# Another order of a pass on SyncE and VectorE in a two-layer graph network, with row numbers read into registers first

## The diff under test

SyncE reads the four row numbers of the windows into registers at the start of its pass. After `load_sums` it loads the first half of the next edges, then (in layer 0) the second half, then stores the four windows; in layer 1 the second half of the edges comes behind the stores. Loading and storing the split edge features comes behind the stores, where it stood before them. VectorE adds the tile's halves in the second supertile of a pass, where it was the first; the reciprocal square root follows in the third and fourth, and `node_shift` moves to the first supertile of the next pass, with `node_norm` on ScalarE. The clearing of layer 1's `acc` goes from SyncE's queue to ScalarE's.

```diff
@@ -870,10 +870,12 @@
     else:
         sp.dma_start(query[:, h, :], query_t[:, e0]).then_inc(e.edge_in[h], 16)
 
-def store_sums(i, j):
+def window_start(i, j):
+    return sp.value_load(base_sb[0:1, bass.ds(QUAD * i + j, 1)], min_val=0, max_val=NPAD - WIN)
+
+def store_sums(i, j, start):
 
     before = 2 * (j // 2) + j % 2 - 2 if j >= 2 else j + 2
-    start = sp.value_load(base_sb[0:1, bass.ds(QUAD * i + j, 1)], min_val=0, max_val=NPAD - WIN)
     to = acc[n][j % 2, bass.ds(start, WIN), :]
     waits_alone(sp, e.sum_done, i + 1, 1)
     waits_alone(sp, e.sum_out[before], 16 * (i + 1) if j >= 2 else 16 * i, 16)
@@ -910,11 +912,6 @@
         sp.wait_ge(e.added, t + 1)
         sp.dma_start(out[tile_rows(t), :], x1_tile(t)).then_inc(e.tile_out, 16)
 
-def zero_next(t):
-    if n == 0:
-        sp.dma_start(acc[1][:, tile_rows(t), :].rearrange("h p f -> p h f"),
-                     zero[0:TR, :].unsqueeze(1).broadcast_to([TR, 2, F])).then_inc(sums_zero1, 16)
-
 def edges_first():
     if n == 0:
         load_split(0)
@@ -927,22 +924,24 @@
         store_split(1)
 
 def quad(i):
+    more_edges = not isinstance(i, int) or (i + 1) * QUAD + 2 < NSUP
+    if within(i - 1, 0, NQUAD):
+        starts = [window_start(i - 1, j) for j in range(QUAD)]
     if within(i - LAG, 0, NTILE):
         windows_stored(i - LAG)
         load_sums(i - LAG)
-    if within(i + 1, 0, NQUAD):
-        load_edges(i + 1, 0)
-        if not isinstance(i, int) or (i + 1) * QUAD + 2 < NSUP:
-            load_edges(i + 1, 1)
+    load_edges(i + 1, 0)
+    if n == 0 and more_edges:
+        load_edges(i + 1, 1)
+    if within(i - 1, 0, NQUAD):
+        for j in range(QUAD):
+            store_sums(i - 1, j, starts[j])
+    if n == 1 and more_edges:
+        load_edges(i + 1, 1)
     if n == 0 and within(i + 3, 0, NQUAD):
         load_split(i + 3)
     if n == 0 and within(i + 2, 0, NQUAD):
         store_split(i + 2)
-    if within(i - 1, 0, NQUAD):
-        for j in range(QUAD):
-            store_sums(i - 1, j)
-    if within(i - LAG, 0, NTILE):
-        zero_next(i - LAG)
     if within(i - LAG - 1, 0, NTILE):
         store_tile(i - LAG - 1)
 
@@ -951,17 +950,17 @@
 
 def drain():
     last = NTILE - 1
+    starts = [window_start(NQUAD - 2, j) for j in range(QUAD)]
+    last_starts = [window_start(NQUAD - 1, j) for j in range(LAST)]
     windows_stored(last - 2)
     load_sums(last - 2)
     for j in range(QUAD):
-        store_sums(NQUAD - 2, j)
+        store_sums(NQUAD - 2, j, starts[j])
     store_tile(last - 3)
     windows_stored(last - 1)
     load_sums(last - 1)
     for j in range(LAST):
-        store_sums(NQUAD - 1, j)
-    for t in range(last - 2, last + 1):
-        zero_next(t)
+        store_sums(NQUAD - 1, j, last_starts[j])
     windows_stored(last)
     load_sums(last)
     for t in range(last - 2, last + 1):
...
@@ -995,14 +993,8 @@
 
 layers = [layer(L0), layer(L1)]
 
-def zero_rest():
-    for h in range(2):
-        sp.dma_start(acc[1][h, TAIL0:ROWS, :].rearrange("(p k) f -> p k f", k=3),
-                     zero[0:(ROWS - TAIL0) // 3, :].unsqueeze(1).broadcast_to([(ROWS - TAIL0) // 3, 3, F])).then_inc(sums_zero1, 16)
-
 with sp.If(is_windowed(sp)):
     layers[0][0]()
-    zero_rest()
     layers[0][1]()
     layers[1][0]()
     layers[0][2]()
...
@@ -1270,6 +1261,10 @@
         wait_for(act, e.sum_out[j], 16 * i)
     act.activation(sums[:, :], sums_ps(), ACT.Copy).then_inc(e.sum_done, 1)
 
+def zero_next(t):
+    act.dma_start(acc[1][:, tile_rows(t), :].rearrange("h p f -> p h f"),
+                  zero[0:TR, :].unsqueeze(1).broadcast_to([TR, 2, F])).then_inc(sums_zero1, 16)
+
 def node_norm(t):
     act.wait_ge(n_shift, t + 1)
     wait_for(act, n_hT_ps, t)
@@ -1295,8 +1290,10 @@
     silu(g + 2, j % 2)
 if n == 0 and j < 2 and within(i + 2, 0, NQUAD):
     (split_high, split_middle)[j](i + 2)
-if n == 0 and j == 3 and within(i - LAG, 0, NTILE):
-    node_norm(i - LAG)
+if n == 0 and j == 0 and within(i - LAG - 1, 0, NTILE):
+    node_norm(i - LAG - 1)
+if n == 0 and j == 3 and within(i - LAG - 1, 0, NTILE):
+    zero_next(i - LAG - 1)
 if n == 0 and j in (1, 2) and within(i - LAG - 1, 0, NTILE):
     pack(g, j % 2, lambda: (node_transposed_out, node_row)[j - 1](i - LAG - 1))
 else:
...
@@ -1374,6 +1375,10 @@
 
 act.dma_start(z1[:, :], z_flat[0:TAIL0].rearrange("(t p) -> p t", p=TR)).then_inc(z1_in, 16)
 act.dma_start(X1[:, :].rearrange("p (t f) -> p t f", f=F), xs[0:TAIL0, :].rearrange("(t p) f -> p t f", p=TR)).then_inc(x1_in, 16)
+for h in range(2):
+    rest = (ROWS - TAIL0) // 3
+    act.dma_start(acc[1][h, TAIL0:ROWS, :].rearrange("(p k) f -> p k f", k=3),
+                  zero[0:rest, :].unsqueeze(1).broadcast_to([rest, 3, F])).then_inc(sums_zero1, 16)
 layers = [layer(L0), layer(L1)]
 with act.If(is_windowed(act)):
     layers[0][0]()
@@ -1486,36 +1491,36 @@
 
 def quad(i):
     t = i - LAG
-    node = n == 0 and within(t, 0, NTILE)
-    node_before = n == 0 and within(t - 2, 0, NTILE)
+    now = within(t, 0, NTILE)
+    node = n == 0 and now
     for j in range(QUAD):
         g = QUAD * i + j
         if n == 0 and j in (1, 2) and within(i + 2, 0, NQUAD):
             (split_remainder, split_low)[j - 1](i + 2)
-        if within(t, 0, NTILE) and j == 0:
+        if n == 0 and j == 0 and within(t - 1, 0, NTILE):
+            node_shift(t - 1)
+        if now and j == 1:
             add_half(t, 0)
-        if node and j in (1, 2):
-            node_rstd(t, 4 * j - 4)
-        if node_before and j == 3:
+        if node and j >= 2:
+            node_rstd(t, 4 * j - 8)
+        select(i + (j + 1) // QUAD, (j + 1) % QUAD)
+        if n == 0 and j == 0 and within(t - 2, 0, NTILE):
             node_skip(t - 2)
-        if node and j == 3:
-            node_shift(t)
-        select(i + (j + 1) // QUAD, (j + 1) % QUAD)
-        if within(t, 0, NTILE) and j == 0:
+        if now and j == 1:
             add_half(t, 1)
-        if node and j in (1, 2):
-            node_rstd(t, 4 * j - 3)
+        if node and j >= 2:
+            node_rstd(t, 4 * j - 7)
         multiply(i, j)
-        if node and j == 0:
+        if node and j == 1:
             node_stats(t)
-        if node and j in (1, 2):
-            node_rstd(t, 4 * j - 2)
+        if node and j >= 2:
+            node_rstd(t, 4 * j - 6)
         if within(g + QUAD, 0, NSUP):
             indices(g + QUAD, j)
-        if node and j == 0:
+        if node and j == 1:
             node_moments(t)
-        if node and j in (1, 2):
-            node_rstd(t, 4 * j - 1)
+        if node and j >= 2:
+            node_rstd(t, 4 * j - 5)
         scale(g + 1, (j + 1) % QUAD)
 
 def first_indices():
...
```

More of the change, by code:

```diff
@@ L1320, in windowed @@
                                 if n == 0:
+                                    node_norm(t - 3)
                                     node_transposed_out(t - 3)
@@ L1329, in windowed @@
                                 if n == 0:
+                                    for u in range(t - 3, t + 1):
+                                        zero_next(u)
                                     node_norm(t - 1)
@@ L1362, in tile @@
                             def tile(t):
+                                zero_next(t)
                                 node_norm(t)
@@ L1538, in drain @@
                                 if n == 0:
+                                    node_shift(t - 3)
                                     node_skip(t - 4)
```

## The computation

```python
def layer(x, ...):                               # cut to one layer; the second differs in its weights
    h = jnp.maximum(_layernorm(x, axis=-1), 0.0)
    h0, h1 = projected(h)                        # per node: the table that is gathered from
    w = silu(edge_attr_12 @ W_fc1) @ W_fc2       # layer 0; layer 1: w = edge_attr_64 @ tp_weight
    e0, e1 = h0[src], h1[src]
    mid = products(w, e0, e1, edge_attr_4)
    sums = jax.ops.segment_sum(mid, dst, num_segments=N)
    return x + skip(h) + projected_out(sums)
```

## Baseline

| what | value |
|---|---|
| time, median of 3 (lowest to highest) | 3266.42 us (3264.18 to 3267.52) |
| the profiled execution: time, span | 3260.72 us, 3259.1 us |
| granted TensorE clock, mean over the span | 0.838 of full |
| PE busy | 2423.1 us (74%) |
| GpSimd (POOL) busy | 1667.0 us (51%) |
| VectorE (DVE) busy | 1508.0 us (46%) |
| ScalarE (ACT) busy | 1257.3 us (39%) |
| VectorE waiting for `accin` from `acc`, layer 0 and layer 1 | 315.1 us and 548.8 us |

### One profiled run, no edit

The page is one execution under the profiler, slowest core; times in us unless marked ns, Lnnn a source line. Parts: engine busy times, 40 slices in busy tenths (PEclk is TensorE's granted clock), DMA queues, the critical chain, the costliest instruction groups (busy, mean ns, idle before and its releaser), DMA issues.

```text
span 3259.1 us, 76054 instructions
## 1 busy us (share of the span) xinstructions
PE 2423.1 (74%) x20252; PEld 1703.8 (52%) x20252; DVE 1508.0 (46%) x5133; ACT 1257.3 (39%) x6585; POOL 1667.0 (51%) x1719
## 2 busy tenths in 40 slices
PE   7867888888887888887786767767676676766766
PEld 5645556565555556565554444444444444444444
DVE  3445555555555555555454434444343443434443
ACT  3334444444444444444343333333333333333333
POOL 3165555555555555555364545445454444544543
PEclk9978888888888888888788887888888888887888
DMA  6453333333333333333232222222222222222222
GB/s 178 130 135 94 91 92 91 91 92 90 91 92 90 92 92 92 92 92 92 64 86 68 68 71 65 69 67 70 69 66 70 67 69 69 66 72 67 69 67 54
DMA packets 268829, 272.26 MB, mean 84 GB/s; under 512 B 88528, under 2 KB 230985, under 8 KB 268655
## 3 DMA queue, kind: packets, MB, share of 16 engines
q0 software_dynamic: 82976, 147.77, 18.3%
q1 hardware_dynamic: 173223, 119.90, 13.3%
q10 hardware_dynamic: 12584, 4.04, 0.6%
HBM read 219.47 MB, written 52.05 MB: 83 GB/s over the span
## 4 chain that ended last, share of the span: by engine, by line
PE 42%; SPq 18%; issue 15%; DMA 13%; DVE 5%; DVEq 1%; ACT 1%; ACTq 0%; POOL 0%; POOLq 0%
PE aps L804 16%; DMA accin<-acc 8%; SPq L876 7%; PE wps L784 7%; PE tps L824 7%; SPq L880 6%; PE wps L782 4%; DMA acc<-sums 4%; DVE Pr L791 3%; PE tps L1109 2%; PE tps L825 2%; PE hps L777 1%; SPq L871 1%; DMA X<-xs 1%; SPq L915 1%
## 5 line engine op out<-in xcount | busy, mean ns | idle before, releaser
L1032 POOL DMA_INDIRECT G<-table,idx x1662 | 1630.1, 981 | 1450.4 <-DVE idx L1414 1018.3
L804 PE MATMUL aps<-Pr,S 128*32 128x160 f32 (+1 forms) x13296 | 869.1, 392 | 671.7 <-DVE Pr L791 642.1
L804 PEld LDWEIGHTS aps<-Pr,S 128*32 128x32 f32 x13296 | 511.9, 126 | 917.3 <-issue 849.5
L1248 ACT ACTIVATE agg_sb<-aps 128x64 f32<-128x64 f32 x554 | 122.1, 220 | 1241.5 <-PE aps L804 1238.1
L793 DVE TENSOR_TENSOR Pr<-wps,G 128x384 f32<-128x384 f32 x554 | 305.4, 551 | 582.6 <-PE wps L784 304.6
L791 DVE TENSOR_TENSOR Pr<-wps,G 128x288 f32<-128x288 f32 x1385 | 549.7, 446 | 0.0
L784 PE MATMUL wps<-tp_sb,query 64*128 64x224 f32 x1662 | 425.8, 393 | 0.0
L1402 DVE TENSOR_TENSOR S<-eq,meta_sb 128x384 f32<-128x384 f32 x554 | 308.9, 558 | 169.0 <-PE aps L804 153.6
L782 PE MATMUL wps<-fc_sb,hid 100*128 100x192 f32 x1662 | 383.6, 375 | 0.0
L784 PEld LDWEIGHTS wps<-tp_sb,query 64*128 64x128 f32 x1662 | 315.7, 204 | 78.6 <-issue 58.2
L782 PEld LDWEIGHTS wps<-fc_sb,hid 100*128 100x128 f32 x1662 | 341.0, 226 | 0.2
(11 more groups left out here) (138 smaller groups left out, 1915.5 us busy)
## 6 DMA issues: line engine op xcount, KB each, us to landing
query<-query_t SPq DMA_DIRECT2D x139, 192.0 KB
G<-table,idx POOLq DMA_INDIRECT x1662
rad<-split_d SPq DMA_DIRECT2D x417, 54.0 KB
accin<-acc SPq DMA_DIRECT2D x138, 113.8 KB
acc<-sums SPq DMA_DIRECT2D x554, 20.0 KB
acc<-zero POOLq DMA_DIRECT2D x20, 400.0 KB, 3.7
acc<-zero SPq DMA_DIRECT2D x69, 113.8 KB
split_d<-rad_p SPq DMA_DIRECT2D x70, 108.0 KB
```

Source lines behind the costliest of these rows:

```text
L804: return nc.tensor.matmul(out_ap, s_ap, p_ap[:, cols], start=start, stop=stop, tile_position=tile)
L1032: pool.indirect_dma_start(out=G[:, j, c, :], out_offset=None, in_=table[n][:, :], in_offset=bass.IndirectOffsetOnAxis(ap=idx[:, j, c:c + 1 ...
```

## Expected

A loop through DRAM (sums stored, tile read back, VectorE, TensorE) bounds the kernel; with slack, 69 passes per layer save 69 x (4.65 + 6.49) = 769 us, but the loop hardly vanishes wholly, so 2500 us, range 2390 to 2720.

## On the chip

Change in run time: -16.2%.

The changed kernel takes 2735.17 us (median of 4, 2729.39 to 2750.96), the kernel before 3266.97 us: a ratio of 0.8378, 95% interval 0.8342 to 0.8415. That is 532 us less. I had forecast 2500 us with a range of 2390 to 2720, so the direction was right and the time lies above the range.

What follows compares the result with a forecast made beforehand.

Steps and rivals of the forecast that it cites:

- a loop through DRAM: SyncE stores sums, reads the tile back, VectorE then TensorE wait; every 20.65 us in layer 0, 22.99 in layer 1.
- adding one supertile later: VectorE's adds of the tile's halves move one supertile later, about 3 us, giving the loop slack.
- a pass of 16.5 us: Layer 1: 15.1 us of TensorE work plus an allowance for remaining waits; 6.49 us saved a pass.
- the registers as a gain: SyncE's window stores: with row numbers in registers, four stores take about 2 us less.
- waits of no named cause: Both layers: 1.4 to 1.7 us a pass allowed over the TensorE and gather times for remaining waits.
- this term: Layer 0's pass: 14.2 us of TensorE work plus remaining waits, 16.0 us; 4.65 us saved a pass.
- the slow spell: TensorE after its idle time: clock 0.50, six L782 matmuls 2.13 us against 1.14; layer 0 some 6.4 us at half clock.
- way to slower: SyncE's four register reads, about 0.43 us each, before the tile's load: 138 passes gain 1.7 us each, 3500 us; chance 0.03.
- twelve gathers of 0.981 us: GpSimd's gathers: 11.8 us a pass, with about 0.2 us between issues some 14.6 us.
- 14.2 us of TensorE work: Layer 0's pass of 20.65 us less 3.28 us idle time, less about 3.2 us for half clock.

## Afterwards

### Why the prediction was right in direction and wrong in size

What sets the end, and in which direction: right. The prediction said that a loop through DRAM bounds the kernel: sums stored, tile read back, added on VectorE, and TensorE idle until then. With that loop cut (the tile read from other data, without a wait, the sums left out of the result) the changed kernel took 2364.6 us instead of 2735.2. It said that adding one supertile later gives the loop slack. The new VectorE order alone, put into the kernel before, took 2698.6 us, all of the gain and 37 us more than the whole change.

Layer 1: near in size, partly by luck. The prediction had a pass of 16.5 us, a gain of 6.49 us on the 22.99 us of one pass; measured are 17.07 us, down from a mean of 23.91, a gain of 6.84 us. Both orders were needed there: the VectorE order alone left the pass at 20.48 us, since the window stores stood behind an edge load that waits for TensorE's weights of the fourth supertile. But the prediction counted the registers as a gain there, about 2 us of store time. They cost: with each row number read at its store again and all else as changed, the pass was 15.46 us, 1.61 less. The 1.4 us that it allowed for waits of no named cause came near the 1.98 us a pass that the reads at the top cost against the same reads behind the edge loads (15.09 us).

Layer 0: this term failed. The prediction took the idle time and the slow spell after it as gone but for 1.4 to 1.7 us of remaining waits, and had 16.0 us a pass. It took 19.32 us, a gain of 1.16 instead of 4.65 us. That is 69 x 3.49 = 241 us too little, about the error of the total (235 us). The cause is the place of the four register reads. SyncE issues nothing for 3.86 us between the row store and the tile's load in the changed kernel, and 1.00 us with the reads moved behind the edge loads: 2.9 us on the loop, where the stores win back 1.3 to 1.4 us in the median (from 4.3 or 4.4 to 2.9 or 3.0 us). The prediction saw that the reads move in front of the load, and as a way to slower priced them at 1.7 us (0.43 us each), but in the sum for its forecast they stand at nothing: it went on as if the loop had vanished. With the reads alone moved behind the edge loads the kernel took 2360.9 us, 374 us less, at 15.26 and 15.09 us a pass.

The second half of the failed term is the clock. The prediction let the slow spell go with the idle time, but some idle time stayed, 2.1 to 3.2 us ahead of the second aggregation (the sums of a pass's second supertile) in 31 of 46 passes, and in 28 of these the clock fell to half. The clock of layer 0 was 0.78, lower than before (0.83). With ten useless matmuls in that idle time, in layer 0 alone, its clock was 1.00, its pass 16.83 us and the kernel 2582.0 us, faster by 153 us with more work. So of the 3.3 us by which the pass lay above its forecast, about 2.5 us (19.32 - 16.83) went with half clock, and about 0.8 us is the loop at full clock with the reads on it. The Trainium skill describes such a pattern in "TensorE: Matmul & The Clock Gate", section "HAM oscillation — how this bites in real kernels": a wait for a DMA in every tile makes TensorE start each tile at the low clock again. The trace agrees in part: the granted clock was 0.50 behind such a wait, but not in every pass, since 14 of the 46 ran at a mean clock of 0.64 without that wait.

The way to slower that the prediction named was a real mechanism and not the sum. It had the reads in front of the tile's load cost 1.7 us a pass and end at 3500 us. Done alone in the kernel before, they make it 3468.7 us, 6.1% slower, with 2.30 us more in layer 0 and 1.01 in layer 1. Within the change the reads at the top cost 323 us: with the reads put back at the stores and the new orders kept, the kernel took 2412.3 us.

Two sums of the prediction do not come out, and nothing hangs on them: twelve gathers of 0.981 us with 0.2 us between them are 14.2 us and not 14.6, and 16.0 us in layer 0 is 1.8 us above its 14.2 us of TensorE work, more than the 1.4 to 1.7 us it names.

Main cause, in numbers: the new VectorE order with its later adds brings 3267 to 2699 us; the new SyncE order with the clearing on ScalarE brings it to 2412; the registers read at the top put it back to 2735, the measured time. By this last step the time missed its forecast.

| version | time | against the line above it |
|---|---|---|
| before | 3266.97 us | |
| VectorE order alone | 2698.63 us | -568 us |
| and SyncE's order, clearing on ScalarE; a read at each store | 2412.32 us | -286 us |
| and the reads in registers at the top (the change) | 2735.17 us | +323 us |
| the change with the reads behind the edge loads | 2360.91 us | -374 us |

The 286 us of the second step come from layer 1 (20.48 to 15.46 us a pass). Layer 0 gains nothing by SyncE's new order (15.22 to 15.54 us): the loading and storing of split features now lies between the last store and the tile's load, a stretch that grew from 2.02 to 2.84 us. That part of the order was not run alone.

### What to carry to other kernels

When a loop through several engines sets the pass, price every instruction by its place in the loop. Here four register reads cost nothing that could be measured in a stretch where SyncE has time, and 323 to 374 us in front of the transfer that closes the loop; so load what a pass needs away from that transfer. Look also at what the consumer of a late transfer could do first: one supertile of other work ahead of the adds was worth 568 to 681 us here, more than any other part. Do not book the return of the full clock before the idle time that brought it down is gone in the sum; a remainder of 2 to 3 us a pass kept the clock of layer 0 at 0.78 here.

### What the runs showed of the hardware that was not expected

Small differences of idle time went with large ones of the clock. Layer 0 ran at 0.99 with 1.26 to 1.55 us of idle time ahead of the second aggregation (a read at each store), and at 0.83 with 0.5 us more on SyncE, after idle times of 2.23 us. The length of one idle time does not decide it: in the changed kernel one of 2.46 us was followed by full clock and one of 2.32 by half. With instructions of layer 0 unchanged, and only layer 1's order edited, its clock was 0.92 and its pass 16.69 instead of 15.54 us, and there the clock fell after 1.31 us of idle time and stayed after 1.69. What decides between the two levels there stays open. A spell at half clock in the changed kernel mostly lasted 14 to 17 us, against 6.7 us in the kernel before, with TensorE busy for 16.35 of 17 us in one of them. While it lasts the slower matmuls fill the idle time; then full clock returns, and with it the idle time.

A row number costs more in a group than between stores: 2.9 us for four in a row at the top of the pass (0.72 each), but the four stores take only 1.3 to 1.7 us more (0.3 to 0.4 each) when each read stands between two of them. The runs do not show why. The load itself is 265 ns in the median; one read with its arithmetic and bounds check is 0.64 us in the chain of waits. The Trainium skill, "DMA: Bandwidth & Descriptors", section "Latency and other measured facts", gives about 600 ns as the least for a `tensor_load`; by the trace that is about the time of the whole read, and the load instruction alone, here from SBUF, stays well under it.
